# Causal attention with two passes over the scores in float32r pieces, weights made already transposed, and the row sums divided in the feed forward phase

### Which function is being tuned?

```python
# y = 8 images x 1024 tokens x 192 channels; 12 heads of 16 channels: 96 (image, head) units
q = (h @ wq.T).reshape(B, S, 12, 16); k, v likewise
scores = jnp.einsum('bqhd,bkhd->bhqk', q, k) / jnp.sqrt(16.)
scores = jnp.where(jnp.tril(ones(S, S)), scores, -1e9)
p = jax.nn.softmax(scores, axis=-1)
o = jnp.einsum('bhqk,bkhd->bqhd', p, v).reshape(B, S, 192)
y = x + o @ wo.T
y = y + gelu(rmsnorm(y, g2) @ w1.T) @ w2.T
```

### What does the change do?

The middle phase stores each of q and k as two float32 pieces: a high one, written as float32r by ScalarE, and the remainder, by VectorE. GpSimd splits nothing any more. The second attention becomes a function of its own, `causal_phase`, with two units side by side in each of 48 slots. The first pass makes the scores of a pair from three products of pieces (48 rows a unit, the units at partitions 0 and 64) and VectorE takes the negated row minimum of each as before; nothing reads the negated scores. GpSimd splits the minima into two pieces, TensorE turns them, ScalarE copies them, and a DMA puts them as two more rows under the queries. The second pass makes the transposed scores, shifted by them, with keys as rows, in 9 granules of 512 columns a unit (only the causal part), behind a bfloat16 matmul that adds the mask of a diagonal block. ScalarE takes the exponential of a granule from PSUM, and what it writes is the weights that TensorE multiplies with the values. The second pass of a pair trails its first by one slot and ends in the slot after. The output goes to DRAM undivided with 16 copies of the row sums; the feed forward phase loads both, and VectorE divides.

```diff
+                def take_lows(b, pieces):
                     for n in pieces:
-                        split.take_third(nc, dve, b, n)
+                        side, _, half = items[n]
+                        at = slice(half * BANK, (half + 1) * BANK)
+                        dve.wait_ge(high_ready.sem, high_ready.after(b, n))
+                        nc.vector.scalar_tensor_tensor(parts[n // HALVES][:, 1, at].bitcast(F32R), ps_qk[:, n % 2, :], 1.0 if side else HEAD_DIM ** -0.5,
+                                                       parts[n // HALVES][:, 0, at], ALU.mult, ALU.subtract).then_inc(low_ready.sem, 1)
...
+                def take_high(b, n):
+                    side, _, half = items[n]
                     act.wait_ge(projected.sem, projected.after(b, n))
-
-                    act.wait_ge(split.rest_ready.sem, split.rest_ready.after(b, n - 2))
-                    nc.scalar.mul(split.raw[:, n % 2, :], ps_qk[:, n % 2, :], 1.0 if items[n][0] else HEAD_DIM ** -0.5).then_inc(split.raw_ready.sem, 1)
+                    if n % HALVES == 0:
+                        act.wait_ge(parts_stored[n // HALVES].sem, parts_stored[n // HALVES].after(b, -1))
+                    nc.scalar.mul(parts[n // HALVES][:, 0, half * BANK:(half + 1) * BANK].bitcast(F32R), ps_qk[:, n % 2, :],
+                                  1.0 if side else HEAD_DIM ** -0.5).then_inc(high_ready.sem, 1)
...
-                    raw(b, 0)
-                    raw(b, 1)
-                    split.round_first(nc, act, b, 0)
                     for n in range(len(items)):
-                        if n + 1 < len(items):
-                            split.round_first(nc, act, b, n + 1)
-                        if n + 2 < len(items):
-                            raw(b, n + 2)
-                        split.round_second(nc, act, b, n)
+                        take_high(b, n)
...
+TERM_ROWS = 3 * HEAD_DIM
+SHIFT_ROWS = 2
+def causal_phase(nc, q_parts, k_parts, v_heads, weighted_t, units, ident_dram):
+    PAIRS = units // 2
+    TILES_2 = 2 * TILES
+    offsets = [sum((TILES - b) * P for b in range(n)) for n in range(TILES + 1)]
+    GRANULES = offsets[TILES] // BANK
+    LATE = 5
+    first_block = [max(b for b in range(TILES) if offsets[b] <= g * BANK) for g in range(GRANULES)]
+    last_block = [max(b for b in range(TILES) if offsets[b] < (g + 1) * BANK) for g in range(GRANULES)]
+    diagonals = [[b for b in range(TILES) if g * BANK <= offsets[b] < (g + 1) * BANK] for g in range(GRANULES)]
+    done_with = [(offsets[b + 1] - 1) // BANK for b in range(TILES)]
+    RING = 3
+    RING_ITEMS = 2 * GRANULES + 1
+    TURN = 2
...
+        def ps(label, shape, dtype=F32):
+            return ctx.enter_context(nc.psum_tensor(f"pd_{label}", shape, dtype))
+        sem = phase_semaphores(nc, ctx, "pd")
+        ident = sb("ident", [P, P])
+        masks = sb("masks", [P, SEQ])
+        later = sb("later", [P, P], BF16)
+        ident_short = sb("ident_short", [P, P], BF16)
+        q_one = [sb(f"q_one{n}", [P, SEQ]) for n in range(2)]
+        k_one = [sb(f"k_one{n}", [P, SEQ]) for n in range(2)]
+        q_two = [sb(f"q_two{n}", [P, SEQ]) for n in range(2)]
+        k_two = [sb(f"k_two{n}", [P, SEQ]) for n in range(2)]
+        values = [sb(f"values{n}", [P, 2, TILES, STRIP]) for n in range(2)]
+        negated = sb("negated", [P, 2, SEQ])
+        row_min = sb("row_min", [P, 2, 2, TILES])
+        shift = sb("shift", [P, 2, SHIFT_ROWS, TILES])
+        shift_rows = sb("shift_rows", [2 * SHIFT_ROWS * TILES, 2, P])
+        weights = sb("weights", [P, 2, offsets[TILES]])
...
+            slot(0, 0, True, False, False)
+            slot(0, 1, True, False, True)
+            with engine.Fori(1, PAIRS // 2) as it:
+                slot(it, 0, True, True, True)
+                slot(it, 1, True, True, True)
+            slot(PAIRS // 2, 0, False, True, True)
+            slot(PAIRS // 2, 1, False, True, False)
+        with nc.Block() as block:
+            @block.sync
+            def _(sp):
+                for progress in stored:
+                    sp.sem_inc(progress.sem, progress.credit)
+                for loaded in shift_loaded:
+                    sp.sem_inc(loaded, 32)
+                sp.dma_start(ident[:, :], ident_dram).then_inc(ident_loaded, 16)
+                sp.wait_ge(fills_set, FILLS)
+                def load_terms(it, n, q, k, first, loaded):
+                    for j in range(2):
+                        at = 64 * j + first
+                        queries = q_parts[bass.ds((it * 2 + n) * 2 + j, 1), :, :, :]
+                        keys = k_parts[bass.ds((it * 2 + n) * 2 + j, 1), :, :, :]
+                        sp.dma_start(k[at:at + 2 * HEAD_DIM, :], keys.rearrange("u d r t -> (u d r) t")).then_inc(loaded, 16)
+                        sp.dma_start(k[at + 2 * HEAD_DIM:at + 3 * HEAD_DIM, :], keys[:, :, 0, :].rearrange("u d t -> (u d) t")).then_inc(loaded, 16)
...
+                def load_one(it, n):
+                    sp.wait_ge(scored.sem, scored.after(it, (n - 1) * TILES_2 - 1))
+                    load_terms(it, n, q_one[n % 2], k_one[n % 2], 0, one_loaded[n % 2])
...
+                def load_shift(it, n):
+                    sp.wait_ge(taken.sem, taken.after(it, turn_place(n)))
+                    for j in range(2):
+                        rows = SHIFT_ROWS * TILES
...
+                slot(0, 0, True, False, False)
+                slot(0, 1, True, False, True)
...
+                    pool.sem_inc(pool_turn, 1)
+                    nc.gpsimd.tensor_copy(shift[:, :, 0, :].bitcast(F32R), row_min[:, n % 2, :, :]).then_inc(shifted.sem, 1)
+                    pool.wait_ge(shifted.sem, shifted.after(it, shift_place(n, 0)))
+                    nc.gpsimd.tensor_tensor(shift[:, :, 1, :], row_min[:, n % 2, :, :], shift[:, :, 0, :], ALU.subtract).then_inc(shifted.sem, 1)
+                def slot(it, n, score, tail, head):
+                    if head:
+                        take_shift(it, n - 1)
+                    else:
+                        pass_over(pool, shifted, it, shift_place(n - 1, 0), SHIFT_ROWS)
+                in_slots(pool, slot)
+            @block.tensor
...
+                def score(it, n, i):
+                    j, t = i % 2, i // 2 if i % 2 == 0 else TILES - 1 - i // 2
+                    item = n * TILES_2 + i
+                    if i == 0:
+                        pe.wait_ge(one_loaded[n], it * 128 + 128)
+                    pe.wait_ge(reduced.sem, reduced.after(it, item - 2))
+                    wide = (t + 1) * P
+                    rows = slice(64 * j, 64 * j + TERM_ROWS)
+                    for at in range(0, wide, BANK):
+                        to = min(wide, at + BANK)
+                        mm = nc.tensor.matmul(ps_scores[:, i % 2, at:to], q_one[n][rows, t * P:(t + 1) * P].bitcast(F32R),
+                                              k_one[n][rows, at:to].bitcast(F32R), start=True, stop=True)
+                    mm.then_inc(scored.sem, 1)
...
+                        pe.wait_ge(two_loaded[side], turns * 128 + 128)
+                        pe.wait_ge(shift_loaded[side], turns * 32 + 64)
+                    for j in range(2):
+                        place = ring_place(n, g, j)
+                        pe.wait_ge(taken.sem, taken.after(it, place_before(place)))
+                    for j in range(2):
...
+                                                  q_two[side][rows, token:token + to - at].bitcast(F32R),
+                                                  start=not diagonals[g] and b == first_block[g], stop=True, skip_group_check=True)
+                        mm.then_inc(made.sem, 1)
+                def turn(it, n):
+                    place = turn_place(n)
+                    pe.wait_ge(shifted.sem, shifted.after(it, shift_place(n, 1)))
+                    pe.wait_ge(taken.sem, taken.after(it, place_before(place)))
+                    nc.tensor.transpose(ps_ring[0:2 * SHIFT_ROWS * TILES, bank_of(place), 0:P],
+                                        shift[:, :, :, :].rearrange("p j r t -> p (j r t)"), ident[:, :]).then_inc(made.sem, 1)
+                def weigh(it, n, b):
+                    side = n % 2
+                    if b == 0:
+                        pe.wait_ge(v_loaded[side], (it + n // 2) * 32 + 32)
+                        pe.wait_ge(moved.sem, moved.after(it, move_place(n - 1)))
+                    pe.wait_ge(taken.sem, taken.after(it, ring_place(n, done_with[b], 1)))
+                    for j in range(2):
+                        for half in range(HALVES):
+                            first = max(b * P, half * BANK)
+                            if first >= (half + 1) * BANK:
+                                continue
+                            strip = STRIP * (2 * j + half)
+                            at = offsets[b] + first - b * P
```

(133 more changed lines are left out.)

173 lines of the change are left out of this document (165 added, 8 removed).

### What does the profiler show before the change?

The page is one execution under the profiler, slowest core; times in us unless marked ns, Lnnn a source line. Parts: engine busy times, 40 slices in busy tenths (PEclk is TensorE's granted clock), DMA queues, the critical chain, the costliest instruction groups (busy, mean ns, idle before and its releaser), DMA issues. The chain is left out here.

```text
span 5141.8 us, 95670 instructions
## 1 busy us (share of the span) xinstructions
PE 4498.3 (87%) x28016; PEld 2739.0 (53%) x28016; DVE 3027.7 (59%) x6096; ACT 2898.2 (56%) x4673; POOL 2098.6 (41%) x1240
## 2 busy tenths in 40 slices
PE   7747999999999999588788888888799999999799
PEld 3324555555555555355344444444456556655587
DVE  8757777777777777465688888888323222223100
ACT  2226988888888888244677777777322222222000
POOL 6538999999999999344100000000100000000121
PEclk9877999999999999788899999999899999999655
DMA  4542222222222122388311111111311011100352
GB/s 135 172 150 77 78 69 73 64 76 66 75 75 59 49 64 72 75 240 239 84 45 41 45 44 41 45 44 42 82 32 32 20 32 29 32 22 14 99 134 55
DMA packets 437127, 375.47 MB, mean 73 GB/s; under 512 B 228867, under 2 KB 340253, under 8 KB 437050
## 3 DMA queue, kind: packets, MB, share of 16 engines
q1 hardware_dynamic: 430362, 358.13, 25.0%
q0 software_dynamic: 6688, 16.41, 1.3%
HBM read 232.54 MB, written 142.34 MB: 73 GB/s over the span
## 5 line engine op out<-in xcount | busy, mean ns | idle before, releaser
L334 DVE CUSTOM_DVE_ANT_0 first_negated<-first_ps_scores,first_masks 128x1024 f32<-128x1024 f32 x768 | 934.6, 1221 | 378.3 <-PE first_ps_scores L247 226.3
L386 ACT ACTIVATE first_probs<-first_negated,first_row_min 128x1024 f32<-128x1024 f32 x768 | 905.4, 1179 | 153.0 <-DVE first_row_min L334 153.0
L259 PE MATMUL first_ps_probs_t<-first_ident,first_probs 128*128 128x128 f32 x6144 | 828.6, 278 | 108.2 <-ACT first_probs L386 57.3
L259 PEld LDWEIGHTS first_ps_probs_t<-first_ident,first_probs 128*128 128x128 f32 x6144 | 697.1, 142 | 361.3 <-issue 198.4
L897 POOL TENSOR_TENSOR lepe_total<-lepe_total,lepe_product 96x1024 f32<-96x1024 f32 x360 | 865.5, 2404 | 2.1
L887 POOL TENSOR_TENSOR lepe_product<-lepe_image,lepe_weights 96x1024 f32<-96x1024 f32 x360 | 698.9, 1943 | 25.9
L395 ACT COPY first_probs_t<-first_ps_probs_t 128x512 f32<-128x512 f32 x1152 | 644.7, 598 | 102.2 <-PE first_ps_probs_t L259 102.0
L334 DVE CUSTOM_DVE_ANT_0 second_negated<-second_ps_scores,second_masks 128x128 f32<-128x128 f32 (+7 forms) x768 | 568.0, 754 | 209.0 <-PE second_ps_scores L247 181.7
L386 ACT ACTIVATE second_probs<-second_negated,second_row_min 128x128 f32<-128x128 f32 (+7 forms) x768 | 591.2, 779 | 94.8 <-DVE second_row_min L334 79.6
L259 PE MATMUL second_ps_probs_t<-second_ident,second_probs 128*128 128x128 f32 x3456 | 520.4, 278 | 69.1 <-ACT second_probs L386 69.0
L247 PE MATMUL first_ps_scores<-first_keys,first_queries 96*128 96x512 bf16 x1536 | 465.7, 385 | 67.6 <-DMA first_keys<-split_k 60.6
(11 more groups left out here) (185 smaller groups left out, 5995.7 us busy)
## 6 DMA issues: line engine op xcount, KB each, us to landing
first_masks<-mask SPq DMA_DIRECT2D x96, 512.0 KB, 7.5
pf_w_in<-w_gate_up SPq DMA_DIRECT2D x32, 696.0 KB
split_k<-pa_parts SPq DMA_DIRECT2D x96, 192.0 KB
first_queries<-split_q SPq DMA_DIRECT2D x96, 192.0 KB, 2.6
first_keys<-split_k SPq DMA_DIRECT2D x96, 192.0 KB, 2.7
split_k<-pc_parts SPq DMA_DIRECT2D x96, 192.0 KB, 2.9
second_queries<-split_q SPq DMA_DIRECT2D x96, 192.0 KB
second_keys<-split_k SPq DMA_DIRECT2D x96, 192.0 KB
```

The source lines that it names most:

```text
L259: tr = nc.tensor.transpose(ps_probs_t[:, h % RING, (b - first) * P:(b - first + 1) * P], probs[:, i % 2, b * P:(b + 1) * P], ident[:, :])
L334: nc.vector.tensor_tensor_reduce(negated[:, i % 2, 0:wide], ps_scores[:, i % 2, 0:wide], added, -1.0, 3.0e38, ALU.add, ALU.min, row_min[:, ...
L386: nc.scalar.activation(probs[:, i % 2, 0:wide], negated[:, i % 2, 0:wide], ACT.Exp, bias=row_min[:, i % items:i % items + 1], scale=-1.0). ...
```

### How long did it take before?

| what | before |
|---|---|
| median of 3 runs | 5143.43 us (5131.45 to 5150.25) |
| span of the profiled execution | 5141.8 us |
| TensorE matmul busy | 4498.3 us, 87% |
| VectorE busy | 3027.7 us, 59% |
| ScalarE busy | 2898.2 us, 56% |
| middle phase, stretch 2180 to 2490 us | TensorE 234.0, VectorE 171.9, ScalarE 140.9 us; DMA share 0.79, 226 GB/s; clock 0.85 |
| second attention, stretch 2520 to 3640 us | TensorE 1001.0, VectorE 896.2, ScalarE 879.1 us; DMA share 0.18, 43 GB/s; clock 1.00 |
| stretch 3700 to 4900 us (feed forward, then experts) | TensorE 1120.5, VectorE 318.2, ScalarE 249.1 us; clock 0.92 |

### Did it help?

Run time stayed within half a per cent, up by 0.29%.

The changed kernel took 5150.56 us (median of 12 runs, 5140.9 to 5165.07) beside 5134.19 us for the kernel before (12 runs). The ratio is 1.0029, with a 95% interval of 1.0018 to 1.0040: slower by a third of a per cent, where 8% faster was forecast. The profiled execution of the changed kernel spans 5139.0 us; it is the fastest of its 12, about 10 us under the median, while that of the kernel before lies about 9 us above its own.

The account below looks back on a forecast made before the run. TensorE was taken to bound most of the causal attention, busy 1001 of 1120 us. Causal attention, middle phase and divisions summed as 5143 - 400 - 35 + 30 = 4738 us, stated as 4730 us, range 4590 to 4930.

Parts of the forecast that it names:

- a causal attention of 750 us: Causal attention: 50 slots of about 15 us make 750 us instead of 1152, minus 400 us.
- TensorE's durations at the full clock could be carried over: Causal attention: TensorE's score and weighing times taken from earlier profile rows, giving 11 to 15 us a slot.
- TensorE's work in the weighing is 3 us a pair without its waits: Weighing in the causal attention: 6.0 us by the row with its waits, 3 without.
- The forecast's other float32 row: TensorE's float32 matmuls in the earlier profile: 243.0 us for 512, read as 0.47 us for 512 columns.
- float32r costs about what bfloat16 does, and that two units on separate rows overlap: Causal scores on TensorE: float32r near bfloat16's 0.36 us for 512 columns or below, 8 to 13 us.
- the rival named in the forecast: Causal scores: float32r twice bfloat16, no overlap, 17 us; slot 24 to 25, kernel about 5200 us; chance of slower 0.05.
- the three engines want 11 to 15 us and, coupled in order, give a slot of 15 us: Causal attention: TensorE, VectorE and ScalarE each want 11 to 15 us; coupled in order, a slot takes about 15 us.
- VectorE and ScalarE would be relieved: Causal attention: VectorE keeps only its reduction, 13 us a pair; ScalarE has exponentials of 10.4 us and 1 us of moves.
- the middle phase would gain 35 us: Middle phase: storing 8 instead of 12 bytes per q and k element and losing GpSimd's steps gives minus 35 us.
- the divisions would cost 30 us: Feed forward phase: 16 divisions, each a reciprocal of 7.0 us plus about 1 for the product, add 30 us.

### Why was the prediction wrong?

The forecast was 4730 us, from a causal attention of 750 us. The causal attention took 1176 us, and the kernel 5150.6 us. The main cause is TensorE's clock. With 48 and 50 of 128 rows in use in the score matmuls, its granted clock had a mean of 0.75 in this phase instead of the 1.00 that it had before the change; the same matmuls put on all 128 rows, with zeros in the added ones, had a clock of 1.00 and took 996.9 us in this phase, and the kernel 4994.5 us, 2.7% below the kernel before. The clock alone doesn't make up the forecast: nearly as much of the miss, 174.9 us, is the float32 weighing, which the forecast priced at less than half. The phase takes its 48 pairs through in slots, one pair's work in each; a time a slot is the phase over 49.

- **That TensorE's durations at the full clock could be carried over.** This is the step that failed by most. The forecast summed 11 to 15 us a slot from rows at 1.00 and had no term for the clock. Before, TensorE made its scores on 96 rows and did its transposes on 128; the change took the transposes away and put narrow matmuls in their place. The phase then alternated, 24 us at 2.4 GHz and 24 us at 1.2 GHz, while TensorE was busy in 93% of it. The clock costs at least 1176.4 - 996.9 = 179.5 us; more, since the kernel on all rows pays for the lost overlap of its two units. Idle time doesn't set the clock apart: it fell behind a stretch in which TensorE was busy 2.51 of 4 us, but with all rows it stayed at 1.00 through stretches of 2.91 and 3.11 of 4 us, and over 700 us TensorE was busy 93% on few rows and 92% on all. With the two units' matmuls one after the other instead of overlapped, and still on 48 and 50 rows, the phase took 1657.7 us at a clock of 0.55, so neither the serial order nor the number of columns explains the 1.00.
- **That TensorE's work in the weighing is 3 us a pair without its waits.** This was mis-sized. The forecast had 6.0 us a pair from a row, and halved it for waits that it took to be hidden in the records. There were none: each record of that row took between 589 and 617 ns (the line at the end of this point; count, then shortest, median and longest in ns). In the stretch of 3209.5 to 3231 us of the changed kernel, at a clock of 1.00, weighing one pair kept TensorE busy 6.80 us. The forecast's other float32 row, 0.47 us for 512 columns, was read as one matmul a record; each float32 matmul is two records, so it costs twice that. A group of 512 columns in four strips takes 1.07 us, and a pair has five whole groups and three shorter ones. At a clock of 1.00 and on all rows, putting the weighing in bfloat16 saved 174.9 us in 49 slots, 3.6 us a slot. The Trainium skill says on the page "FP8 and Floating Point Precision", section "TensorE Precision Notes", that true float32 takes four passes through the array. The trace agrees. A record took 605 ns for 512 columns and 279 ns for 128 in float32, and 390 and 224 ns in bfloat16: 0.85 and 0.43 ns a further column. With two records a matmul in float32 that is 1.70 beside 0.43 ns, close to four times; the remaining 0.17 us of a record doesn't grow with the columns.

```profile
L277 PE MATMUL second_ps_out<-second_probs_t,second_values x2304: 589/592/617, 2495.0 to 3634.2; 128*32 128x512 f32 x192
```

- **That float32r costs about what bfloat16 does, and that two units on separate rows overlap.** Both held, so the rival named in the forecast, float32r at twice the price without overlap, isn't what happened; that its 24 to 25 us a slot and 5200 us came near the 24.0 us and 5150.6 us is a coincidence. The shortest score matmuls, of 128 columns, took 217 ns in float32r and 219 ns in bfloat16 before. At the full clock two 512-column matmuls of two units took 0.49 us, and 0.63 us once both used all rows, so the overlap saved 0.14 us. The Trainium skill, "TensorE: Matmul & The Clock Gate", section "Part 3: Packing small matmuls — row/col tiling", says that matmuls at different row positions run concurrently, and the trace agrees. The Trainium skill, on the same page in section "HAM oscillation — how this bites in real kernels", puts a falling clock down to gaps in which TensorE idles. Here no gap is needed to stay low: the clock was 0.50 over stretches with TensorE busy 4.00 of 4 us. The measurement decides.
- **That the three engines want 11 to 15 us and, coupled in order, give a slot of 15 us.** The forecast's own terms for TensorE, 8 to 13 us of scores and 3 to 6 us of weighing, reach to 19 us, so the 15 us didn't follow from them. It also had no term for the 16 small bfloat16 matmuls a pair that add the masks of the diagonal blocks, which were busy 2.1 us a slot with all rows. With the clock at 1.00, all rows and bfloat16 weighing, a slot takes 16.8 us, 822.0 us for the phase; TensorE is busy 15.2 us of it and waits for the other engines in nearly all of the rest. So 822 - 750 = 72 us of the miss are left for the coupling and the lost overlap, which no run separates, 174.9 us belong to the weighing and 179.5 us to the clock: together the 426 us between 750 and 1176.
- **That VectorE and ScalarE would be relieved.** Right, and it didn't shorten the phase: both then idled about 600 us of it, nearly all of it for TensorE.
- **That the middle phase would gain 35 us.** It gained 17.3 us in the profiled execution of the changed kernel, and 3 to 15 us in those of three others with the same middle phase. GpSimd's split is gone and less is stored, but TensorE was busy 234.0 of 310 us there before, and is 223.8 of 285 us now.
- **That the divisions would cost 30 us.** They cost about 10 us. Sixteen reciprocals of 1024 columns take 6.54 us each and the products 1.22 us, as summed, but only the first is waited for: TensorE's wait for the first heads went from 12.6 to 22.8 us, as the lines below show (the wait before, then after; then the reciprocal with count, shortest, median and longest in ns). In the 1000 us from 3790 us on, TensorE is busy 957.3 us with the divisions and without.

```profile
PE pe_ps_rows L1569 <- DMA pe_heads<-heads_t: 12.6, 1, 12.6
```

```profile
PE pe_ps_rows L1953 <- DVE pe_heads L2108: 22.8, 1, 22.8
...
L2106 DVE RECIPROCAL pe_inverse<-pe_sums x16: 6537/6539/6550, 3641.0 to 4606.8; 96x1024 f32<-96x1024 f32 x16
```

What stays open: which of the two score passes brings the clock down, and how many rows would be enough, since only 48 and 50, and all 128, were measured on this mix. Whether the transposes on 128 rows were what kept the clock at 1.00 before was not tested, as no run put them back. That spreading the last weighings over three steps moved the clock (0.59 instead of 0.75) was seen and not taken apart.

### What carries over to other kernels?

Before replacing wide TensorE work by narrow, look at what may be keeping the clock up; here the clock fell when transposes on 128 rows made way for matmuls on 48 and 50, and the forecast had counted the transposes as a cost only. Where matmuls use few rows and the granted clock is below 1.00 while TensorE is busy, pad the operand that is cheap to pad with zeros up to all rows; it costs no columns, though it takes away the overlap of two units on separate rows (0.63 instead of 0.49 us for two matmuls), and here it gave 3%. Divide a group's busy time by the matmuls that the program has, not by the profile's records, before taking a price from it.

### What did the runs show of the hardware that was not expected?

- Rows that multiply by zeros count for the clock. With the scores on all 128 rows, 80 and 78 of them zero in the queries, the granted clock was 1.00. With the scores on 48 and 50 rows it was 0.75, and 0.55 when the two units' matmuls didn't overlap. With bfloat16 weighing it was 1.00 on all rows too, and 0.50 on 48 and 50.
- A TensorE that is busy 4.00 of 4 us can stay at 1.2 GHz for about 24 us on end, and in one kernel at 95% busy for the whole window of 700 us.
- Less work can leave the clock lower. With few rows, bfloat16 weighing brought the mean clock from 0.75 to 0.50 and gained 79 us in the phase; on all rows the same edit gained 175 us.
